# Layer norm 3: rows 0 and 1 normalised by VectorE in one operation each

## The chip, the cores and the metric

One core of a Trainium2 chip runs the whole kernel. Its engines work side by side, each through its own queue in order: TensorE (PE: matmuls and transposes, results in PSUM banks), ScalarE (ACT), VectorE (DVE), GpSimd (POOL, which does not read PSUM in this kernel) and SyncE (SP, which issues most transfers). An instruction that needs another engine's result waits on a semaphore, and everything behind it on its engine waits too. The metric is the device time of one execution in microseconds, lower is better.

## What is computed

Two residual blocks, four layers, each behind a layer norm without scale or shift, on x of 2 x 256 rows by 512:

```
x = x + xattn0(layernorm(x), ctx)   # both sides rounded to 0..255, then a matmul per batch
x = x + ffn0(layernorm(x))          # dense 512x512 + 8 experts of rank 16, top 2 by a small router
x = x + xattn1(layernorm(x), ctx)   # Q, K projections with bias, softmax, attn @ ctx
x = x + ffn1(layernorm(x))          # dense 512x512 + bias + 16 summed updates of rank 16

layernorm(x) = (x - mean(x)) / sqrt(var(x) + 1e-5)
```

## The kernel before

The 512 rows are four row tiles t = 0..3 of 128 (two per batch, TPB = 2). Nothing loops at run time: the program of each engine is written out by hand, and its order is the order of the Python calls. Matmuls that need full precision are made of three passes over a high part (rounded, made by ScalarE) and a low part (the rest, made by VectorE or GpSimd): names end in `_h` and `_l`, helpers in `_high` and `_low`.

A layer norm LN1 to LN4 takes the same road per row tile: VectorE takes `bn_stats` (`row_statistics`, L712) and `bn_aggr`, adds epsilon (`moments`, L721, variance in `ve`); GpSimd takes the inverse root (`inverse_root`, L321, into `rstd`) and the factor -mean * rstd (`norm_rows`, L329, into `nmr`); ScalarE applies both in one activation (`normalised`, L508, into `y`). TensorE turns y by four 128 x 128 transposes (`turn`, L1081), ScalarE evacuates the high part (`yT_evac`, L514) and VectorE the low part (`rows_low`, L781). LN1 alone goes another way: statistics of x, GpSimd's `affine`, and a rounding on ScalarE and VectorE (`rows_scaled` L470, `l0_round` L744); the context is scaled by ScalarE and rounded by VectorE in four pieces (`ctx_scaled` L478, `ctx_round` L749).

Around LN3: `lora` ends row tile t's second layer, `x2` (L904) adds it to `res`. TensorE then has `key_bias` (L1028, L1030; it needs `vu_l`, made by VectorE's `vu_low`, L736), `query_bias` (13 small matmuls, L1020 and L1021), the turns of rows 0 and 1, the last three fold matmuls (L1131), and `queries` (L1156, L1157 with yT_h, L1160 with yT_l). `queries(0, (0, 1, 2))` needs yT_h and yT_l of rows 0 and 1; the turns of rows 2 and 3 come behind it. `scores(2)` needs all eight pieces of `cT_l`, which GpSimd makes (`cT_low`, L343), as it does `ctx_l` (`ctx_low`, L343) and the products y * u (`shift_products`, L376).

Semaphores count: `y_ready` one per activation of LN2 to LN4, `nmr_ready` one per factor, `rstd_ready` one per root (the seventh and eighth are those of LN3's rows 0 and 1).

Of the kernel before, what the change touches and what calls it, by code (L numbers as in the profile page):

```python
# [89 lines left out]
def two_blocks(nc, x_d, ctx_d, ctxT_d, wq_d, wk_d, wT_d, la_d, lb_d, w1T_d, a_d, b_d, bias_d, vecs_d, out_d):  # L90
    es = ExitStack()
    with es:
# [116 lines left out]
        def V(name, rows=slice(0, P)):  # L209
# [3 lines left out]
            ones_filled id_ready rstd_ready vq_ready vq_p0 vq_r vq_p1 vq_p2 vu_ready vu_hi vu_lo ones_rounded cq_ready la_lo wT_lo eb_ready ctx_lo cT_lo weff_lo shift_prod resb_ready  # L213
            x_u ctx_u m_hi u_sb aqT_ready la_hi wT_hi ctx_hi cT_hi yT_hi tmp_sb hr_ready gex_ready
            ea_hi eb_hi lb_hi ea_lo eb_lo lb_lo tmpT_hi tmpT_lo fold_sb weff_hi q_hi shift_sum probs p_hi
# [12 lines left out]
        LN1, LN2, LN3, LN4 = (i * NT for i in range(4))  # L228
        YT = {LN2: 0, LN3: NT, LN4: 2 * NT}
        half = [(b, slice(h * CT // 2, (h + 1) * CT // 2)) for b in range(BATCH) for h in range(2)]  # L230

# [3 lines left out]

        ROUTER_ROOT = 5
        AQT_BANK, L0_BANK = 4, (7, 5, 7, 5)
        SB_BANK = 6
# [62 lines left out]
        def _(pool):  # L301
# [69 lines left out]
            def shift_products(t):  # L371

                pool.wait_ge(S["y_ready"], NT + t + 1)
                if t >= 1:
                    pool.wait_ge(S["shift_sum"], t)
                nc.gpsimd.tensor_tensor(prod[:], y[t][:], u_bc[:], ALU.mult).then_inc(S["shift_prod"], 1)  # L376
# [27 lines left out]
            low("eb_hi", 2, "eb_lo", eb_l[:, 1, :], eb[:, 1, :], eb_h[:, 1, :])  # L404
            low("lb_hi", 1, "lb_lo", lb_l[:], lb[:], lb_h[:])
            vq_rest(0)
            ctx_low(0)
            ctx_low(1)
            cT_low(0)
            cT_low(1)  # L410
            vq_rest(1)
            norm_rows(LN3, 1)
            norm_rows(LN3 + 1, 1)
            cT_low(2)
# [11 lines left out]
            cT_low(5)  # L426
            cT_low(6)
            cT_low(7)
            weff_sum(2)
            ctx_low(2)  # L430
            weff_low(0)
            ctx_low(3)
            ctx_low(4)
# [7 lines left out]
            pool.wait_ge(S["d_bias"], 16)  # L441
            norm_rows(LN4 + 0, 1)
            biased(0)
            norm_rows(LN4 + 1, 1)
            biased(1)
            norm_rows(LN4 + 2, 1)
            biased(2)
            norm_rows(LN4 + 3, 1)
            biased(3)

        @block.scalar
        def _(act):
# [49 lines left out]
            def normalised(ln, t):  # L502

                i = ln + t
                act.wait_ge(S["nmr_ready"], YT[ln] + t + 1)
                if ln == LN4:
                    act.wait_ge(S["shift_prod"], t + 1)
                nc.scalar.activation(y[t][:], res[:, t, :], ACT.Identity, bias=nmr[:, i:i + 1], scale=rstd[:, i:i + 1])\  # L508
                    .then_inc(S["y_ready"], 1)
# [53 lines left out]
            act.wait_ge(S["d_la"], 16)  # L563
            nc.scalar.copy(la_h, la).then_inc(S["la_hi"], 1)
            act.wait_ge(S["d_wT"], 16)
            wT_high(0)
            aqT_evac(1)
            wT_high(1)
# [12 lines left out]
            for r in range(RT):  # L581
                nc.scalar.copy(ea_h[:, r, :], ea[:, r, :]).then_inc(S["ea_hi"], 1)
            normalised(LN2, 2)
            tmp_evac(1)
            normalised(LN2, 3)
            yT_evac(LN2, 2)
# [21 lines left out]
            for i in range(2):  # L608
                act.wait_ge(S["tmpT_done"], i + 1)
                nc.scalar.copy(tmpT_h[:, 2 * i:2 * i + 2, :], bank[TMP_BANK[i]][:, 0:2 * P].rearrange("p (t n) -> p t n", t=2))\  # L610
                    .then_inc(S["tmpT_hi"], 1)
            vq_part(1)
            cT_high(2)
            cT_high(3)
            fold_evac(0)
            cT_high(4)
# [3 lines left out]
            fold_evac(1)  # L620
            normalised(LN3, 0)
            fold_evac(2)
            normalised(LN3, 1)
            yT_evac(LN3, 0)
# [20 lines left out]
            q_evac(1)  # L645
            weff_high(0)
            weff_high(1)
            softmax(0)
            softmax(1)
            p_evac(0)  # L650
            softmax(2)
            weff_high(2)
# [15 lines left out]
        def _(dve):  # L668
# [106 lines left out]
            def res_statistics(ln, t, written):  # L775
                dve.wait_ge(S[written], t + 1)
                row_statistics(ln + t, res[:, t, :])

            def rows_low(ln, t):
                dve.wait_ge(S["yT_hi"], YT[ln] + t + 1)  # L780
                tt(yT_l[:, :, t, :], bank[TILE_BANK[t]][:].rearrange("p (k t) -> p k t", k=KT),  # L781
                   yT_h[:, :, t, :].bitcast(F32), ALU.subtract).then_inc(S["yT_lo"], 1)
# [13 lines left out]
            l0_round(0)  # L796
            l0_round(1)
            l0_row_statistics(2)
            ctx_round(1)
            l0_row_statistics(3)  # L800
# [66 lines left out]
            for t in range(NT):  # L867
# [4 lines left out]
            ts(gd[:, 2:3], gmax[:, 2, 1:2], gmax[:, 2, 0:1], None, ALU.subtract).then_inc(S["gd_ready"], 1)  # L872
            ts(gd[:, 3:4], gmax[:, 3, 1:2], gmax[:, 3, 0:1], None, ALU.subtract).then_inc(S["gd_ready"], 1)
            own.need(own.n)
            tt(oh[:], iota_at.unsqueeze(1).unsqueeze(1).to_broadcast([P, NT, TOP, EXPERTS]),
               gidx[:, :, 0:TOP].unsqueeze(3).to_broadcast([P, NT, TOP, EXPERTS]), ALU.is_equal).then_inc(S["onehot"], 1)
            dve.wait_ge(S["gex_ready"], 2)
            inverse = own.mark(nc.vector.reciprocal(rden[:], gden[:]))
# [49 lines left out]
            def out(i):  # L928
                t, cols = outs[i]
                dve.wait_ge(S["resb_ready"], t + 1)  # L930
                dve.wait_ge(S["fin_done"], i + 1)
                tt(res[:, t, cols], bank[FIN_BANK[i]][:, cols], resb[:, t, cols], ALU.add).then_inc(S["out_ready"], 1)
            x2(0)
            res_statistics(LN3, 0, "x2_ready")
            x2(1)
            moments((LN3 + 0,))
            res_statistics(LN3, 1, "x2_ready")
            moments((LN3 + 1,))
            x2(2)
            vu_low()  # L940
            res_statistics(LN3, 2, "x2_ready")
            x2(3)
            rows_low(LN3, 0)
            rows_low(LN3, 1)
            res_statistics(LN3, 3, "x2_ready")
            moments((LN3 + 2, LN3 + 3))
            query_bias()
            rows_low(LN3, 2)
# [9 lines left out]
            row_max(2)  # L958
            p_low(0)
            p_low(1)  # L960
            row_max(3)
            x3(0)
# [22 lines left out]
        def _(pe):  # L985
# [81 lines left out]
            def turn(ln, t):  # L1067

                pe.wait_ge(S["y_ready"], YT[ln] + t + 1)
                if ln == LN4 and t < 2:  # L1070
# [143 lines left out]
            sums(1)  # L1214
            sums(2)
            sums(3)
            quantised(2)
            quantised(3)
# [27 lines left out]
            main(3, range(3, KT))  # L1246
            fold(0, range(3, 6))
            fold(1, range(4))
            turn_experts(0)
            turn_experts(1)  # L1250
            ins.then_inc(S["cnt_done"], 1)
            lora(0)
# [5 lines left out]
            fold(3, range(3))  # L1258
            key_bias()
            query_bias()  # L1260
            turn(LN3, 0)
            turn(LN3, 1)
# [85 lines left out]
```

## Time and profile before

| | |
|---|---|
| median of 3 runs | 110.28 us (109.79 to 110.62) |
| the profiled execution: own time | 109.73 us |
| its span, first to last instruction | 107.9 us |
| busy, TensorE / VectorE / ScalarE / GpSimd | 95% / 65% / 58% / 67% of the span |
| granted TensorE clock | 1.00 |

Rows of a timeline give the start in us from the span's start, the duration in us, engine, line, operation, out<-in by the program's names, partitions x elements and type, and how many are merged in the row. In brackets: how long the engine sat idle before it, and what released it. An operation's start is the earlier one's start plus its step; durations of neighbours overlap by some 0.07 us on VectorE and ScalarE and more on TensorE, whose ends are modelled.

### The profile page before, as it was taken

How to read it: one execution, taken by the hardware profiler on the slowest of the kernel's cores; microseconds unless marked ns; L12 is line 12 of the kernel's file. 1: busy time of each engine (PE TensorE's matmuls, PEld its weight loads, DVE VectorE, ACT ScalarE, POOL GpSimd, SP SyncE). 2: the span in 40 equal slices, each digit the busy share in tenths (PEclk: the TensorE clock that was granted, in tenths of full speed). 3: DMA queues.
4: the chain of work that ended last, by engine and by line, in shares of the span. 5: the costliest groups of instructions: out<-in, count | busy, mean ns of one | idle time of the engine just before them, and what ended most of it. 6: DMA issues, size and time to landing. Idle time of an engine off the chain costs nothing.

```text
span 107.9 us, 1704 instructions
## 1 busy us (share of the span) xinstructions
PE 103.0 (95%) x581; PEld 80.0 (74%) x581; DVE 69.9 (65%) x197; ACT 62.3 (58%) x115; POOL 72.7 (67%) x84
## 2 busy tenths in 40 slices
PE   6999999999999999989979999999999999999990
PEld 6844345455988987768769999888888888888890
DVE  0196699998997988859953171563506893952741
ACT  3103698698996739189875799952470444253100
POOL 4002406459899889996999779999999875284000
DMA  2999999999950040000000000000000000000072
GB/s 63 287 357 352 377 394 417 405 427 407 425 222 6 0 97 3 6 0 0 0 0 0 9 0 0 0 0 0 0 0 6 0 3 0 0 0 0 9 283 97
DMA packets 4712, 12.55 MB, mean 116 GB/s; under 512 B 608, under 2 KB 1632, under 8 KB 4192
## 3 DMA queue, kind: packets, MB, share of 16 engines
q1 hardware_dynamic: 4416, 11.99, 29.6%
q10 hardware_dynamic: 288, 0.46, 1.4%
q8 instruction: 4, 0.07, 0.3%
q14 instruction: 4, 0.03, 0.1%
HBM read 11.40 MB, written 1.05 MB: 115 GB/s over the span
## 4 chain that ended last, share of the span: by engine, by line
PE 82%; DMA 5%; ACT 3%; DVE 2%; SPq 2%; POOL 2%; issue 1%; DVEq 0%; POOLq 0%
PE bank L992 14%; PE bank L994 14%; PE bank L993 14%; DMA x<-in_x 5%; PE bank L1010 5%; PE bank L1081 5%; PE bank L1131 4%; PE bank L1156 4%; PE bank L1160 4%; PE bank L1157 4%; PE bank L1057 3%; PE bank L1096 2%; PE bank L1179 2%; PE bank L1047 2%; PE bank L1099 2%; ACT qi L470 1%
## 5 line engine op out<-in xcount | busy, mean ns | idle before, releaser
L321 POOL TENSOR_TENSOR rstd<-ve,mhalf 128x2 f32<-128x2 f32 (+1 forms) x13 | 8.7, 667 | 20.1 <-DVE nmean L732 8.2
L781 DVE TENSOR_TENSOR yT_l<-bank,yT_h 128x512 fp32r<-128x512 f32 x12 | 8.1, 689 | 11.3 <-ACT yT_h L514 11.3
L1010 PE MATMUL bank<-wk,wq 128*128 128x512 f32 x32 | 14.6, 597 | 0.0
L508 ACT ACTIVATE y<-res,nmr,rstd 128x512 f32<-128x512 f32 x12 | 9.6, 817 | 5.1 <-POOL nmr L329 5.1
L514 ACT CAST yT_h<-bank 128x512 fp32r<-128x512 f32 x12 | 6.8, 588 | 7.6 <-PE bank L1081 7.4
L343 POOL TENSOR_TENSOR ctx_l<-ctx,ctx_h 128x512 fp32r<-128x512 f32 x8 | 10.3, 1309 | 0.0
L1010 PEld LDWEIGHTS bank<-wk,wq 128*128 128x128 f32 x32 | 5.8, 190 | 6.0 <-issue 5.5
L343 POOL TENSOR_TENSOR cT_l<-cT,cT_h 128x512 fp32r<-128x512 f32 x8 | 10.1, 1290 | 0.0
L1156 PE MATMUL bank<-yT_h,m_h 128*128 128x256 f32 x32 | 8.2, 288 | 0.6 <-ACT yT_h L514 0.6
L478 ACT ACTIVATE cu<-ctx,vecs,con 128x1024 int32<-128x1024 f32 x4 | 4.9, 1237 | 6.5 <-DMA ctx<-in_ctx 6.5
L712 DVE BATCH_NORM_STATS2 st<-res 128x6 f32<-128x512 f32 x12 | 8.1, 687 | 0.2
L1157 PE MATMUL bank<-yT_h,m_l 128*128 128x256 f32 x32 | 8.0, 283 | 0.0
L992 PE MATMUL bank<-weff_h,yT_h 128*128 128x512 f32 (+1 forms) x20 | 7.2, 362 | 0.0
L994 PE MATMUL bank<-weff_h,yT_l 128*128 128x512 f32 (+1 forms) x20 | 7.0, 349 | 0.0
L993 PE MATMUL bank<-weff_l,yT_h 128*128 128x512 f32 (+1 forms) x20 | 7.0, 348 | 0.0
L1156 PEld LDWEIGHTS bank<-yT_h,m_h 128*128 128x128 f32 x32 | 6.1, 192 | 1.0 <-ACT u_bc L626 1.0
L1081 PE MATMUL bank<-ident,y 128*128 128x128 f32 x48 | 6.8, 274 | 0.0
L992 PE MATMUL bank<-wT_h,yT_h 128*128 128x512 f32 x16 | 6.7, 418 | 0.0
L992 PE MATMUL bank<-ctx_h,p_h 128*128 128x512 f32 x16 | 6.5, 409 | 0.0
L1081 PEld LDWEIGHTS bank<-ident,y 128*128 128x128 f32 x48 | 5.7, 142 | 1.1 <-ACT y L508 0.4
L992 PE MATMUL bank<-cT_h,q_h 128*128 128x512 f32 x16 | 6.3, 396 | 0.0
L994 PE MATMUL bank<-wT_h,yT_l 128*128 128x512 f32 x16 | 6.3, 392 | 0.0
(175 smaller groups left out, 296.3 us busy)
## 6 DMA issues: line engine op xcount, KB each, us to landing
ctx<-in_ctx SPq DMA_DIRECT2D x4, 512.0 KB, 8.8
cT<-in_ctxT SPq DMA_DIRECT2D x2, 1024.0 KB, 12.5
x<-in_x SPq DMA_DIRECT2D x2, 512.0 KB, 7.2
wT<-in_wT SPq DMA_DIRECT2D x1, 1024.0 KB, 12.9
w1T<-in_w1T SPq DMA_DIRECT2D x1, 1024.0 KB, 14.2
wq<-in_wq SPq DMA_DIRECT2D x3, 256.0 KB, 6.7
wk<-in_wk SPq DMA_DIRECT2D x3, 256.0 KB, 7.2
out<-res SPq DMA_DIRECT2D x3, 256.0 KB, 2.0
```

What stands on the lines that cost most here:

```text
L321: nc.gpsimd.tensor_tensor(rstd[:, i:i + n], ve[:, i:i + n], mhalf[:, 0:n], ALU.pow)\
L343: nc.gpsimd.tensor_tensor(lo, raw, hi.bitcast(F32), ALU.subtract).then_inc(S[lo_sem], 1)
L508: nc.scalar.activation(y[t][:], res[:, t, :], ACT.Identity, bias=nmr[:, i:i + 1], scale=rstd[:, i:i + 1])\
L712: made[i] = own.mark(nc.vector.bn_stats(st[:, i, :], row))
L781: tt(yT_l[:, :, t, :], bank[TILE_BANK[t]][:].rearrange("p (k t) -> p k t", k=KT), yT_h[:, :, t, :].bitcast(F32), ALU.subtract).then_inc(S[ ...
L992: mm(out, sh, mh, start=first and i == 0, stop=False)
L993: mm(out, sh, ml, start=False, stop=False)
L994: ins = mm(out, sl, mh, start=False, stop=last and i == n - 1)
L1010: ins = mm(bank[m][:], wq[:, k, m * P:(m + 1) * P], wk[:, k, :], start=k == 0, stop=k == KT - 1)
L1081: ins = nc.tensor.transpose(to[:, k * P:(k + 1) * P], y[t][:, k * P:(k + 1) * P], ident[:])
L1156: mm(to, m_h[:, k, cols], high[:, k, :], start=k == 0, stop=False)
L1157: mm(to, m_l[:, k, cols], high[:, k, :], start=False, stop=False)
```

## The change

VectorE normalises row tiles 0 and 1 of LN3 itself, by one `tensor_scalar` each (`normalised_early`: subtract the mean, multiply by rstd), as soon as GpSimd's root is there, and reports on a new semaphore `y_early`. ScalarE's two activations and GpSimd's two factors for these rows are gone; counts on `y_ready` and `nmr_ready` shrink by two (`YS`). `turn` and `shift_products` of these rows wait for `y_early`. Beside that, calls are put in another order on all engines but SyncE. The diff, cut to its core, with the hunks of GpSimd first, then ScalarE, VectorE and TensorE:

```
+        YS = {LN2: 0, LN3: NT - TPB, LN4: 2 * NT - TPB}
+        ROOTS_LN3 = 7
...
             def shift_products(t):
-                pool.wait_ge(S["y_ready"], NT + t + 1)
+                if t < TPB:
+                    pool.wait_ge(S["y_early"], t + 1)
+                else:
+                    pool.wait_ge(S["y_ready"], YS[LN3] + t + 1)
...
-            norm_rows(LN3, 1)
-            norm_rows(LN3 + 1, 1)
+            inverse_root(LN3, 1)
+            inverse_root(LN3 + 1, 1)
...
             cT_low(6)
+            ctx_low(2)
+            ctx_low(3)
             cT_low(7)
...
             def normalised(ln, t):
-                act.wait_ge(S["nmr_ready"], YT[ln] + t + 1)
+                act.wait_ge(S["nmr_ready"], YS[ln] + t + 1)
...
             fold_evac(1)
-            normalised(LN3, 0)
             fold_evac(2)
-            normalised(LN3, 1)
             yT_evac(LN3, 0)
...
+            def normalised_early(t):
+                dve.wait_ge(S["rstd_ready"], ROOTS_LN3 + t)
+                i = LN3 + t
+                ts(y[t][:], res[:, t, :], mv[:, i, 0:1], rstd[:, i:i + 1], ALU.subtract, ALU.mult).then_inc(S["y_early"], 1)
...
             l0_round(1)
+            ctx_round(1)
             l0_row_statistics(2)
-            ctx_round(1)
             l0_row_statistics(3)
...
             def turn(ln, t):
-                pe.wait_ge(S["y_ready"], YT[ln] + t + 1)
+                if ln == LN3 and t < TPB:
+                    pe.wait_ge(S["y_early"], t + 1)
+                else:
+                    pe.wait_ge(S["y_ready"], YS[ln] + t + 1)
...
```

Other calls that change places: GpSimd's `lb_l` piece goes behind `vq_rest(0)` and `ctx_low(0)`; each second `norm_rows` of LN4 goes ahead of a `biased`; ScalarE's `aqT_evac(1)` goes ahead of `wT_high(0)`, `normalised(LN2, 3)` ahead of `tmp_evac(1)`, `fold_evac(0)` ahead of two `cT_high`, `softmax(0)` ahead of `weff_high(1)`, `softmax(2)` ahead of `p_evac(0)`; VectorE's one-hot compare (L875) goes ahead of the last gate difference (L873), `row_max(3)` ahead of `p_low(1)`; TensorE's `quantised(2)` goes ahead of `sums(3)`. The line that signals `cnt_done` moves in the text but belongs to the same matmul.

VectorE in layer norm 1, rows of x and pieces of the context (`cu`, `cq`), before:

```order
L744 TENSOR_SCALAR qb<-qi_104 128x512
L712 BN_STATS st<-x 128x6
L749 TENSOR_SCALAR cq<-cu_85 128x1024
L712 BN_STATS st<-x 128x6
L696 SCALAR_TENSOR_TENSOR vq<-wk,vecs,vq 128x512
```

and of the change:

```order
L747 TENSOR_SCALAR qb<-qi_104 128x512
L752 TENSOR_SCALAR cq<-cu_85 128x1024
L715 BN_STATS st<-x 128x6 x2
L699 SCALAR_TENSOR_TENSOR vq<-wk,vecs,vq 128x512
```

The second rounding of the context moved ahead of the statistics of row tile 2.

TensorE at the start of layer norm 3 (`vu_h`, `vu_l`: key bias; `vq_p`, `bdot`: query bias; `y_95`, `y_96`: y of row tiles 0 and 1), before:

```order
L1028 MATMUL bank<-vu_h,ones_r 128x512
L1030 MATMUL bank<-vu_l,ones_r 128x512
L1020 MATMUL bank<-ones_b,vq_p 128x1 x12
L1021 MATMUL bank<-bdot,ones 128x1
L1081 MATMUL bank<-ident,y_95 128x128 x4
L1081 MATMUL bank<-ident,y_96 128x128 x4
L1131 MATMUL bank<-eb_h,ea_h 128x512
```

and of the change:

```order
L1038 MATMUL bank<-vu_h,ones_r 128x512
L1040 MATMUL bank<-vu_l,ones_r 128x512
L1094 MATMUL bank<-ident,y_95 128x128 x4
L1030 MATMUL bank<-ones_b,vq_p 128x1 x12
L1031 MATMUL bank<-bdot,ones 128x1
L1094 MATMUL bank<-ident,y_96 128x128 x4
L1144 MATMUL bank<-eb_h,ea_h 128x512
```

The turn of row tile 0 moved ahead of the query bias.

VectorE in layer norm 3, from the second row tile's variance on (`res<-bank,sa,res` is x2), before; `vu_l` stands here behind x2 of row tile 2:

```order
L721 TENSOR_SCALAR ve<-mv 128x1
L904 SCALAR_TENSOR_TENSOR res<-bank,sa,res 128x512
L736 TENSOR_TENSOR vu_l<-vu,vu_h 128x512
L712 BN_STATS st<-res 128x6
L904 SCALAR_TENSOR_TENSOR res<-bank,sa,res 128x512
L781 TENSOR_TENSOR yT_l<-bank,yT_h 128x4x128 x2
L712 BN_STATS st<-res 128x6
L718 BN_AGGR mv<-st 128x2 x2
```

and of the change, where `vu_l` has gone ahead of x2 of row tile 0:

```order
L724 TENSOR_SCALAR ve<-mv 128x1
L785 TENSOR_SCALAR y_95<-res,mv,rstd 128x512
L912 SCALAR_TENSOR_TENSOR res<-bank,sa,res 128x512
L785 TENSOR_SCALAR y_96<-res,mv,rstd 128x512
L789 TENSOR_TENSOR yT_l<-bank,yT_h 128x4x128
L715 BN_STATS st<-res 128x6
L761 TENSOR_SCALAR cvec<-bank 128x5
L912 SCALAR_TENSOR_TENSOR res<-bank,sa,res 128x512
L789 TENSOR_TENSOR yT_l<-bank,yT_h 128x4x128
L715 BN_STATS st<-res 128x6
```

The two normalisations came in, and the first yT_l moved ahead of the statistics of row tile 2 and of x2 of row tile 3.

## Rows read from the trace of the kernel before

**Rows 1.** The page, busy us (share of the span) and instructions per engine.

```profile
PE 103.0 (95%) x581; PEld 80.0 (74%) x581; DVE 69.9 (65%) x197; ACT 62.3 (58%) x115; POOL 72.7 (67%) x84
```

**Rows 2.** Timeline of VectorE, layer norm 1 (start, us, engine, line, operation).

```profile
13.95 0.70 DVE L712 BATCH_NORM_STATS2 st<-x 128x6 f32<-128x512 f32 x1
14.62 0.69 DVE L749 TENSOR_SCALAR cq<-cu 128x1024 bf16<-128x1024 int32 x1
15.23 0.69 DVE L712 BATCH_NORM_STATS2 st<-x 128x6 f32<-128x512 f32 x1
```

**Rows 3.** Timeline of ScalarE, from layer norm 1 to layer norm 2.

```profile
13.36 1.23 ACT L478 ACTIVATE cu<-ctx,vecs,con 128x1024 int32<-128x1024 f32 x1
...
24.51 0.81 ACT L508 ACTIVATE y<-res,nmr,rstd 128x512 f32<-128x512 f32 x1 [0.49 <-POOL nmr L329]
```

**Rows 4.** Timeline of TensorE at the start of layer norm 2.

```profile
25.49 1.25 PE L1081 MATMUL bank<-ident,y 128*128 128x128 f32 x8
26.86 0.38 PE L1096 MATMUL bank<-la_hl,yT_h 128*128 128x320 f32 x1
```

**Rows 5.** DMA issues between 5.2 and 5.7 us (xcount, KB, us from issue to landing).

```profile
x<-in_x SPq DMA_DIRECT2D x1, 512.0 KB, 8.8
```

**Rows 6.** Timeline of SyncE, the same stretch.

```profile
5.15 0.58 SPq L267 DMA_DIRECT2D x<-in_x  x1
```

**Rows 7.** Timeline of TensorE, layer norm 3.

```profile
52.25 0.39 PE L1028 MATMUL bank<-vu_h,ones_r 128*128 128x512 f32 x1
52.59 0.50 PE L1030 MATMUL bank<-vu_l,ones_r 128*128 128x512 f32 x1
...
53.47 1.07 PE L1081 MATMUL bank<-ident,y 128*128 128x128 f32 x8
...
54.61 0.39 PE L1131 MATMUL bank<-eb_l,ea_h 128*128 128x512 f32 x1
54.84 0.40 PE L1131 MATMUL bank<-eb_h,ea_l 128*128 128x512 f32 x1
55.85 0.36 PE L1156 MATMUL bank<-yT_h,m_h 128*128 128x256 f32 x1 [0.61 <-ACT yT_h L514]
...
56.89 0.64 PE L1160 MATMUL bank<-yT_l,m_h 128*128 128x256 f32 x4
...
60.25 1.03 PE L1081 MATMUL bank<-ident,y 128*128 128x128 f32 x8
```

**Rows 8.** Timeline of ScalarE, layer norm 3.

```profile
54.14 0.59 ACT L514 CAST yT_h<-bank 128x512 fp32r<-128x512 f32 x1 [0.61 <-PE bank L1081]
...
55.10 0.60 ACT L514 CAST yT_h<-bank 128x512 fp32r<-128x512 f32 x1
...
58.72 1.52 ACT L508 ACTIVATE y<-res,nmr,rstd 128x512 f32<-128x512 f32 x2 [0.31 <-POOL nmr L329]
```

**Rows 9.** Timeline of VectorE, layer norm 3.

```profile
51.20 0.74 DVE L904 SCALAR_TENSOR_TENSOR res<-bank,sa,res 128x512 f32<-128x512 f32 x1
51.86 0.68 DVE L736 TENSOR_TENSOR vu_l<-vu,vu_h 128x512 fp32r<-128x512 f32 x1
...
55.74 0.69 DVE L781 TENSOR_TENSOR yT_l<-bank,yT_h 128x512 fp32r<-128x512 f32 x1 [0.28 <-ACT yT_h L514]
56.35 0.68 DVE L712 BATCH_NORM_STATS2 st<-res 128x6 f32<-128x512 f32 x1
```

**Rows 10.** Line L693: xcount, duration ns min/median/max, first and last start us, form.

```profile
L693 DVE TENSOR_SCALAR vq<-wk,vecs x1: 479/479/479, 6.2 to 6.2; 128x512 f32<-128x512 f32 x1
```

**Rows 11.** Line L321, GpSimd's root, columns as in rows 10.

```profile
L321 POOL TENSOR_TENSOR rstd<-ve,mhalf x13: 550/690/1135, 10.2 to 96.1; 128x2 f32<-128x2 f32 x7, 128x1 f32<-128x1 f32 x6
```

**Rows 12.** Timeline of GpSimd ahead of the scores.

```profile
66.55 3.82 POOL L343 TENSOR_TENSOR cT_l<-cT,cT_h 128x512 fp32r<-128x512 f32 x3
```

**Rows 13.** Timeline of TensorE, first matmul of scores(2).

```profile
73.79 0.39 PE L992 MATMUL bank<-cT_h,q_h 128*128 128x512 f32 x1
```

**Rows 14.** Line L875, the one-hot compare, columns as in rows 10.

```profile
L875 DVE TENSOR_TENSOR oh<-bank,gidx x1: 214/214/214, 43.1 to 43.1; 128x64 bf16<-128x64 f32 x1
```

More of the change, by code:

```diff
@@ L213, in two_blocks @@
             ones_filled id_ready rstd_ready vq_ready vq_p0 vq_r vq_p1 vq_p2 vu_ready vu_hi vu_lo ones_rounded cq_ready la_lo wT_lo eb_ready ctx_lo cT_lo weff_lo shift_prod resb_ready
-            x_u ctx_u m_hi u_sb aqT_ready la_hi wT_hi ctx_hi cT_hi yT_hi tmp_sb hr_ready gex_ready
+            y_early x_u ctx_u m_hi u_sb aqT_ready la_hi wT_hi ctx_hi cT_hi yT_hi tmp_sb hr_ready gex_ready
             ea_hi eb_hi lb_hi ea_lo eb_lo lb_lo tmpT_hi tmpT_lo fold_sb weff_hi q_hi shift_sum probs p_hi
@@ L404, in _ @@
             low("eb_hi", 2, "eb_lo", eb_l[:, 1, :], eb[:, 1, :], eb_h[:, 1, :])
-            low("lb_hi", 1, "lb_lo", lb_l[:], lb[:], lb_h[:])
             vq_rest(0)
             ctx_low(0)
+            low("lb_hi", 1, "lb_lo", lb_l[:], lb[:], lb_h[:])
             ctx_low(1)
@@ L427, in _ @@
             cT_low(6)
+            ctx_low(2)
+            ctx_low(3)
             cT_low(7)
             weff_sum(2)
-            ctx_low(2)
             weff_low(0)
-            ctx_low(3)
             ctx_low(4)
@@ L442, in _ @@
             norm_rows(LN4 + 0, 1)
+            norm_rows(LN4 + 1, 1)
             biased(0)
-            norm_rows(LN4 + 1, 1)
             biased(1)
             norm_rows(LN4 + 2, 1)
+            norm_rows(LN4 + 3, 1)
             biased(2)
-            norm_rows(LN4 + 3, 1)
             biased(3)
@@ L564, in _ @@
             nc.scalar.copy(la_h, la).then_inc(S["la_hi"], 1)
+            aqT_evac(1)
             act.wait_ge(S["d_wT"], 16)
             wT_high(0)
-            aqT_evac(1)
             wT_high(1)
@@ L583, in _ @@
             normalised(LN2, 2)
+            normalised(LN2, 3)
             tmp_evac(1)
-            normalised(LN2, 3)
             yT_evac(LN2, 2)
@@ L612, in _ @@
             vq_part(1)
+            fold_evac(0)
             cT_high(2)
             cT_high(3)
-            fold_evac(0)
             cT_high(4)
@@ L646, in _ @@
             weff_high(0)
+            softmax(0)
             weff_high(1)
-            softmax(0)
             softmax(1)
+            softmax(2)
             p_evac(0)
-            softmax(2)
             weff_high(2)
@@ L872, in _ @@
             ts(gd[:, 2:3], gmax[:, 2, 1:2], gmax[:, 2, 0:1], None, ALU.subtract).then_inc(S["gd_ready"], 1)
-            ts(gd[:, 3:4], gmax[:, 3, 1:2], gmax[:, 3, 0:1], None, ALU.subtract).then_inc(S["gd_ready"], 1)
             own.need(own.n)
@@ L876, in _ @@
                gidx[:, :, 0:TOP].unsqueeze(3).to_broadcast([P, NT, TOP, EXPERTS]), ALU.is_equal).then_inc(S["onehot"], 1)
+            ts(gd[:, 3:4], gmax[:, 3, 1:2], gmax[:, 3, 0:1], None, ALU.subtract).then_inc(S["gd_ready"], 1)
             dve.wait_ge(S["gex_ready"], 2)
@@ L932, in out @@
                 tt(res[:, t, cols], bank[FIN_BANK[i]][:, cols], resb[:, t, cols], ALU.add).then_inc(S["out_ready"], 1)
+            vu_low()
             x2(0)
@@ L938, in _ @@
             moments((LN3 + 1,))
+            normalised_early(0)
             x2(2)
-            vu_low()
+            normalised_early(1)
+            rows_low(LN3, 0)
             res_statistics(LN3, 2, "x2_ready")
+            query_bias()
             x2(3)
-            rows_low(LN3, 0)
             rows_low(LN3, 1)
@@ L946, in _ @@
             moments((LN3 + 2, LN3 + 3))
-            query_bias()
             rows_low(LN3, 2)
@@ L959, in _ @@
             p_low(0)
+            row_max(3)
             p_low(1)
-            row_max(3)
             x3(0)
@@ L1215, in _ @@
             sums(2)
+            quantised(2)
             sums(3)
-            quantised(2)
             quantised(3)
@@ L1247, in _ @@
             fold(0, range(3, 6))
+            ins.then_inc(S["cnt_done"], 1)
             fold(1, range(4))
@@ L1250, in _ @@
             turn_experts(1)
-            ins.then_inc(S["cnt_done"], 1)
             lora(0)
@@ L1259, in _ @@
             key_bias()
+            turn(LN3, 0)
             query_bias()
-            turn(LN3, 0)
             turn(LN3, 1)
```

## The prediction, made before the change was timed

> **What bounds the kernel now.** I read the page's busy times first: TensorE is busy 103.0 of 107.9 us, no other engine over 73 [rows 1]. So a change pays only where TensorE stands still or is handed its work late. TensorE's timeline has two such places that this change touches, and each is read from the engines that feed it.
>
> The first is the start of layer norm 2. The eight transposes of rows 0 and 1 begin at 25.49, the first router matmul at 26.86 [rows 4]; the transposes of row 0 wait for y by ScalarE, whose first activation starts at 24.51, released by GpSimd's factor [rows 3]. Behind that stands VectorE's run of statistics and roundings of layer norm 1. In it statistics of row 2 run at 13.95, the second rounding of the context at 14.62, statistics of row 3 at 15.23 [rows 2], and from there to the statistics of layer norm 2 VectorE has no idle mark. Whatever is lost there arrives at 24.51 in full. The rounding could not have begun sooner: it reads what ScalarE writes from 13.36 for 1.23 us, so until 14.59 [rows 3].
>
> The second is layer norm 3. TensorE begins the two bias matmuls at 52.25 and 52.59, 0.34 apart where its steady step is 0.23 (54.61 to 54.84) [rows 7]: the second waits for vu_l, which VectorE starts at 51.86 [rows 9]. Then come query_bias, eight transposes from 53.47, three fold matmuls, and an idle stretch until the queries start at 55.85, released by the second yT_h of ScalarE [rows 7, 8]. The fold's last matmul starts at 54.84 and takes a step of 0.23, so TensorE stands still for 55.85 - 55.07 = 0.78 us. With the 0.11 of vu_l that is all the change can win here: 0.89.
>
> **The change, first part: layer norm 1.** The context rounding now stands ahead of the statistics of row 2. VectorE cannot start it before ScalarE ends at 14.59, so it starts at 14.62 as before, and both statistics follow where one did. The former work of 13.95 to 14.62 is idle time, and all behind the pair moves by one statistics step. From 14.62 the rounding holds VectorE 0.61 (to 15.23) [rows 2], and a statistics step is of the same size, 0.60. So y of row 0 starts at 25.11 instead of 24.51, ends 0.81 later at 25.92 [rows 3], and the transposes, which had 0.1 to spare at 25.49, start at 25.98: **+0.5** on TensorE, with the router at 27.35 [rows 4].
>
> The bound from the other side is a transfer. The second half of x is issued at 5.15 [rows 6] and lands 8.8 later [rows 5], at 13.95, which is exactly when the statistics of row 2 start. The old order waits for that landing, the new one does not. If in other executions it lands later by L, the kernel before has lost L as well, and the exchange costs 0.5 - L: between 0 and 0.5. I take 0.5, the value of the trace.
>
> **Second part: layer norm 3.** In the clock of before, vu_l is early and the second bias matmul runs at 52.48, so the transposes of row 0 can start at 52.71. Is y there? The new operation is one tensor_scalar from SBUF to SBUF; its nearest rows are the two of line L693, of the same shape and type with one scalar factor instead of two, 0.48 each (one is shown) [rows 10]. Below they bound it; above, the 0.74 that x2 takes at 51.20 [rows 9]. vu_l now stands ahead of the rows and costs at most its 0.68. So row 0 is normalised from 51.20 + 0.68 = 51.88 to 52.36 (52.62 at the upper bound), ahead of 52.71. x2 of row 2 holds VectorE 0.66, so row 1 is normalised from 52.94 to 53.42. GpSimd's root for it takes 0.55 [rows 11] and lies beside the first normalisation and x2 (1.06). Removed on ScalarE: two activations of 0.8, no longer ahead of its yT_h; removed on GpSimd: two factors.
>
> Transposes of row 0 take 0.45 (eight from 53.47 to 54.38), query_bias 0.54 (0.88 between 52.59 and 53.47, less 0.34). So row 1 is turned at 53.70, early enough after 53.42, ScalarE evacuates it 0.67 later (as 53.47 to 54.14) at 54.37, is done at 54.97, and the queries start 0.15 later: 55.12 [rows 7, 8]. That is 0.73 earlier.
>
> But most of it is given back one step on. The queries need yT_l of both rows 1.04 after their start (55.85 to 56.89) [rows 7], so at 56.16. VectorE now does after yT_h of row 0 (53.97): yT_l 0.61 [rows 9], statistics 0.6, the small cvec 0.1, x2 of row 3 0.66, and only then yT_l of row 1, 0.69. It ends at 56.64. Before, x2 of row 3 and those statistics were done in the idle time ahead, and yT_l ended at 55.74 + 0.69 = 56.43 [rows 9], in time for 56.89. So TensorE stops again, until about 56.7: the gain is 56.89 - 56.7 = **0.2**, with bounds of 0 (VectorE 0.2 slower) and 0.73.
>
> Rows 2 and 3 hold just: their statistics now start at 56.56 instead of 56.35 [rows 9], y of row 3, which ended at 60.24 [rows 8], ends at 60.45, and is asked for at 60.25 - 0.2 + 0.45 = 60.50 [rows 7].
>
> GpSimd's root shows what sharing can do: 13 of them take 0.55 at the least, 0.69 in the median, 1.135 at the most [rows 11]. The Trainium skill, "GPSIMD Engine Reference", section "Key points", says that GpSimd shares its SBUF interfaces with VectorE and contends with its operations in a two-port mode or with two SBUF inputs. By that rule the new normalisations could each hold a GpSimd start, here on the way to y of rows 2 and 3: 1.135 - 0.69 = 0.44, of which 0.05 is covered, so the sum would be up to 0.4 higher. By the median row nothing is added, and I add nothing.
>
> **Moved at no price.** The one-hot compare now precedes the last gate difference, which delays the routing weights by up to that compare's 0.21 [rows 14]; ten matmuls between the counts and the transposes of the weights hide it; uncovered, 0.2. aqT's copy ahead of a cast, and the first fold copy ahead of casts of cT: ScalarE has the same sum, and the casts' readers on GpSimd come later. lb_l behind two GpSimd operations: its reader is TensorE's lora, several us later. The softmax, p and weff swaps, and biased behind the next factor: TensorE has no idle mark from 56 to the end, and none of these results is asked for within an operation's length; a miss costs one operation, 0.6 to 1.3. sums(3) behind a quantised step delays a 4-column read only.
>
> **Sum.** 0.5 - 0.2 = +0.3 us. Against the profiled execution's own 109.73 that is 110.03; the median of the runs is 0.55 above that execution, so 110.28 + 0.3 = **110.6**.
>
> **Rivals.**
> A. The exchange in layer norm 1 costs nothing, because x lands 0.5 or more later in most executions. For it: landing and start coincide at 13.95 [rows 2, 5, 6], so the old order has no slack. Against: the median execution must be late by half a microsecond in this transfer alone. 110.28 - 0.2 = 110.1.
> B. yT_l of row 1 is in time, the 0.73 stays: it needs VectorE 0.5 faster between 53.97 and 56.64, where it has five operations of known length. +0.5 - 0.73: 110.05. With A, 109.55.
> C. Slower: GpSimd becomes the bound at scores(2). cT_l's last piece ended at 66.55 + 3.82 = 70.37 [rows 12] and was needed at 73.79 [rows 13]. Two ctx_l pieces of 1.27 now stand ahead: 72.9, against 73.59; of 3.4 us 0.7 remain. It decides once GpSimd is over 0.7 late: each held start costs 0.44, so four of them (1.76) stall TensorE by 1.1: 110.6 + 1.1 = 111.7. Against: its three pieces there take 1.27 each, unheld.
>
> **How the numbers follow.** The forecast (0.5 lost, 0.2 won) has 0.52, with its own range of 110.2 to 111.0; A 0.22, B 0.11, A with B 0.06, C 0.06, the rest 0.03. The range must hold the forecast, A and B (0.85): from 110.05 to the forecast with no gain, 110.8. The runs before lie 0.4 to each side of their middle, so **109.7 to 111.2**. A change of 1% (1.1 us) is about what a measurement of this kernel can tell from none. Faster by more (under 109.18): A with B and a low draw, and half the rest, 0.06. Slower by more (over 111.38): C and a little, 0.07. Within 1%: 0.87.
>
> **What would show it.** Right, if VectorE stands idle ahead of the second rounding near 13.9 and TensorE's first router matmul comes at 27.3; if the queries start some 0.7 earlier than that shift alone would give, and an idle mark by yT_l appears at their first low matmul. Wrong, if the router matmul stays at 26.9 (A), if that low matmul runs unstopped (B), or if scores(2) waits for GpSimd (C). A normalisation longer than 0.74 would break the second part; so would one waiting for its root.

## The result, and the profile after

The changed kernel takes 111.2 us (median of 36 runs, 110.19 to 112.79) against 110.02 for the kernel before, run beside it (36 runs, 109.57 to 110.89). The ratio is 1.0086 with a 95% interval of 1.0067 to 1.0105: **slower by 0.95 us** (0.0086 x 110.02). It leaves out the seven runs of the changed kernel that lie over 1.5% above its fastest, and so is smaller than that of these two medians. The profiled execution took 111.39 us (its span is 109.6), 1.66 us over that of before (109.73). The forecast was 110.6, so +0.3, with a range of 109.7 to 111.2. The sign is right, the time stands at the upper end of the range, and the loss is three times the forecast's.

The page's busy line of the changed kernel answers to [rows 1]: TensorE and VectorE are busier by 0.4 and 1.9 us, and the waits of TensorE (engine, line, what it waited for, us in total, times, longest) name two that the kernel before does not have, for VectorE's y and for ScalarE's.

```profile
PE 103.4 (94%) x581; PEld 80.3 (73%) x581; DVE 71.8 (66%) x199; ACT 61.0 (56%) x113; POOL 73.3 (67%) x82
```

```profile
PE bank L1094 <- DVE y L785: 0.8, 1, 0.8
PE bank L1049 <- DVE qb L747: 0.7, 2, 0.5
PE bank L1094 <- ACT y L513: 0.6, 1, 0.6
```

**Layer norm 1.** The timeline of VectorE, answering to [rows 2], shows the exchange as it was expected: 0.70 idle until ScalarE has `cu`, the rounding at 14.54, both statistics behind it.

```profile
12.84 0.99 DVE L747 TENSOR_SCALAR qb<-qi 128x512 bf16<-128x512 int32 x2
14.54 0.69 DVE L752 TENSOR_SCALAR cq<-cu 128x1024 bf16<-128x1024 int32 x1 [0.70 <-ACT cu L483]
15.14 1.28 DVE L715 BATCH_NORM_STATS2 st<-x 128x6 f32<-128x512 f32 x2
```

What was not expected comes 3 us later. GpSimd's two affines (`aff`, one column each) take 2.16 us; in the kernel before the same pair takes 1.17. First the timeline of GpSimd, changed kernel and then before, next VectorE's and ScalarE's of the changed kernel, last TensorE's:

```profile
18.46 2.16 POOL L340 TENSOR_SCALAR aff<-nmean,rstd,vecs 128x1 f32<-128x1 f32 x2
```

```profile
17.95 1.17 POOL L338 TENSOR_SCALAR aff<-nmean,rstd,vecs 128x1 f32<-128x1 f32 x2
```

```profile
18.87 1.28 DVE L752 TENSOR_SCALAR cq<-cu 128x1024 bf16<-128x1024 int32 x2
20.07 0.42 DVE L747 TENSOR_SCALAR qb<-qi 128x512 bf16<-128x512 int32 x1
21.50 0.43 DVE L747 TENSOR_SCALAR qb<-qi 128x512 bf16<-128x512 int32 x1 [1.01 <-ACT qi L475]
```

```profile
20.65 0.81 ACT L475 ACTIVATE qi<-x,aff,rstd 128x512 int32<-128x512 f32 x1 [1.00 <-POOL aff L340]
```

```profile
26.87 1.37 PE L1094 MATMUL bank<-ident,y 128*128 128x128 f32 x8 [0.59 <-ACT y L513]
28.30 0.38 PE L1109 MATMUL bank<-la_hl,yT_h 128*128 128x320 f32 x1
```

The second affine ends only when both roundings of the context (18.87 to 20.15) and the rounding of x behind them (20.07 to 20.49) are done: 18.46 + 2.16 = 20.62. ScalarE waits for it 1.00, VectorE behind ScalarE 1.01, TensorE 0.59, and the first router matmul starts at 28.30 instead of 26.86 [rows 4]. Counted from VectorE's pair of `qb` that is 28.30 - 12.84 = 15.46 against 26.86 - 12.92 = 13.94: 1.52 later, not 0.5.

**Layer norm 3.** The timeline of VectorE, answering to [rows 9], and that of GpSimd over the same stretch:

```profile
48.93 1.40 DVE L739 TENSOR_TENSOR vu_l<-vu,vu_h 128x512 fp32r<-128x512 f32 x1
...
53.57 0.54 DVE L785 TENSOR_SCALAR y<-res,mv,rstd 128x512 f32<-128x512 f32 x1
54.02 0.74 DVE L912 SCALAR_TENSOR_TENSOR res<-bank,sa,res 128x512 f32<-128x512 f32 x1
54.69 1.36 DVE L785 TENSOR_SCALAR y<-res,mv,rstd 128x512 f32<-128x512 f32 x1
55.97 0.68 DVE L789 TENSOR_TENSOR yT_l<-bank,yT_h 128x512 fp32r<-128x512 f32 x1
```

```profile
47.27 2.51 POOL L345 TENSOR_TENSOR cT_l<-cT,cT_h 128x512 fp32r<-128x512 f32 x2
49.74 1.61 POOL L360 TENSOR_TENSOR vq_p<-vq,vq_p 128x512 bf16<-128x512 f32 x1
...
53.73 0.79 POOL L323 TENSOR_TENSOR rstd<-ve,mhalf 128x1 f32<-128x1 f32 x1 [0.46 <-DVE ve L724]
54.49 3.94 POOL L345 TENSOR_TENSOR cT_l<-cT,cT_h 128x512 fp32r<-128x512 f32 x3
```

Two equal operations, 0.54 and 1.36: the second starts when GpSimd has just begun a cT_l piece. `vu_l`, 0.68 before, takes 1.40 in its new place, where it too meets one. Operations that read a PSUM bank, as x2 and yT_l, have their old lengths beside the same pieces, and so have the statistics (0.68 at 56.57), which read one tensor in SBUF. TensorE pays at the turn of row 1 (rows answering to [rows 7]):

```profile
54.17 0.65 PE L1094 MATMUL bank<-ident,y 128*128 128x128 f32 x4
...
56.10 0.66 PE L1094 MATMUL bank<-ident,y 128*128 128x128 f32 x4 [0.78 <-DVE y L785]
...
57.52 0.35 PE L1169 MATMUL bank<-yT_h,m_h 128*128 128x256 f32 x1
...
58.62 0.39 PE L1173 MATMUL bank<-yT_l,m_h 128*128 128x256 f32 x1
...
62.08 0.49 PE L1094 MATMUL bank<-ident,y 128*128 128x128 f32 x3
```

Since the two executions are shifted against each other by layer norm 1, I count this part from TensorE's first lora matmul, at 46.89 before and 48.37 after. The queries start 57.52 - 48.37 = 9.15 behind it, before 55.85 - 46.89 = 8.96; the turn of row 2 comes 13.71 behind it against 60.25 - 46.89 = 13.36, and the span ends 61.2 behind it against 61.0. So layer norm 3 does not win 0.2: it loses 0.35 up to the turn of row 2, of which 0.2 is left at the end.

### The profile page after: what moved, and what is told of

Read it like the earlier page. It is cut to its first block, busy times and chain, and to the rows that moved or that the text cites. A ratio compares the mean times of both kernels' runs of the same rounds, so it can differ in the third digit from the quotient of the medians.

```text
span 109.6 us, 1702 instructions
## 1 busy us (share of the span) xinstructions
PE 103.4 (94%) x581; PEld 80.3 (73%) x581; DVE 71.8 (66%) x199; ACT 61.0 (56%) x113; POOL 73.3 (67%) x82
## 4 chain that ended last, share of the span: by engine, by line
PE 65%; DVE 14%; DMA 5%; ACT 5%; POOL 5%; issue 2%; SPq 2%; DVEq 0%; POOLq 0%
PE bank L1002 14%; PE bank L1004 14%; PE bank L1003 13%; DMA x<-in_x 5%; DVE st L715 5%; PE bank L1094 4%; PE bank L1169 4%; PE bank L1173 4%; PE bank L1170 3%; PE bank L1144 3%; POOL aff L340 3%; PE bank L1109 2%; ACT qi L475 2%; POOL rstd L323 2%; DVE res L912 2%
## 5 line engine op out<-in xcount | busy, mean ns | idle before, releaser
L1020 PE MATMUL bank<-wk,wq 128*128 128x512 f32 x32 | 14.6, 599 | 0.0
L513 ACT ACTIVATE y<-res,nmr,rstd 128x512 f32<-128x512 f32 x10 | 7.8, 812 | 5.2 <-POOL nmr L331 5.2
```

The costliest lines, as they stand in the source:

```text
L1020: ins = mm(bank[m][:], wq[:, k, m * P:(m + 1) * P], wk[:, k, :], start=k == 0, stop=k == KT - 1)
```

## The experiments

Theory: in both parts an operation of VectorE or GpSimd is held by one of the other engine that runs at the time, in layer norm 1 the affine, in layer norm 3 `vu_l` and the second normalisation; without these holds the prediction's own sum is right. Rivals: the exchange is free or dear by the landing of x; the normalisations wait for their roots or for x2; and whatever is won at the queries is given back behind them.

**1. The change without the exchange in layer norm 1.**

```diff
-            ctx_round(1)
             l0_row_statistics(2)
+            ctx_round(1)
```

> The change, with the statistics of row 2 of layer norm 1 ahead of the context rounding again. In the changed kernel's profile the first router matmul came 1.44 us later than before (28.30 against 26.86), and the queries 1.67 later (57.52 against 55.85). Theory: the 1.44 belongs to the exchange, 0.6 by its place and the rest because GpSimd's second affine then took 1.84 us beside two roundings of VectorE; undone, the router matmul is back at 26.9 and the kernel at before plus 0.0 to 0.3, what layer norm 3 loses. The prediction's sizes: 0.5 less than the change, that is before plus 0.4. Rival: the exchange costs nothing, the loss lies in layer norm 3, and the time stays at before plus 1.0.

110.41 against 110.29 us on the same chip, ratio 1.0015 (0.998 to 1.005). So the exchange carries most of the loss: 1.0086 - 1.0015 = 0.0071, or 0.78 us. In the trace `vu_l` takes 1.43 and the second normalisation 1.36 again, and the span ends 61.2 behind the first lora matmul, the 0.2 over before that the changed kernel shows. (Run 3 has 61.2 as well; runs 2, 11 and 12, with the layer norm 3 of before, have 60.9 to 61.0.) The holds in layer norm 3 don't depend on the exchange.

**2. The exchange alone,** the same two lines turned round in the kernel before.

> The kernel before with that exchange as its only edit. Theory: plus 1.0 to 1.4 us, the router matmul near 28.2, GpSimd's second affine of layer norm 1 over 1.5 us long. The prediction's size: plus 0.5, with the affine as short as before (0.85). Rival, the exchange is hidden by a late landing of x: plus 0.

110.63 against 110.29, ratio 1.0026 (0.9994 to 1.0058). Its trace shows the pair of affines at 2.16 us and `vu_l` at 0.68, so the long affine comes with the exchange alone. The interval left open whether the loss is 0 or 0.6, so the same kernel was timed again (run 11).

**3. The changed kernel, where VectorE's third and fourth rounding wait for the last affine.**

```diff
             base(1)
+            dve.wait_ge(S["aff_ready"], NT)
             ctx_round(2)
```

> The change with one wait added: VectorE starts the third context rounding only when both of GpSimd's second pair of affines are written. Theory: the affine is held by the roundings, which read and write SBUF at the same time; with the wait it takes 0.33 instead of 1.84, the last rounding of x starts about 0.7 earlier, and the time is 0.7 less than the change's, before plus 0.3. Rival: the affine's length has another cause, its time stays above 0.8, and the wait costs VectorE what it waits: before plus 1.0 to 1.3.

111.0 against 110.29, ratio 1.0054 (1.0024 to 1.0083). The affines are down to 0.66 for both:

```profile
18.65 0.66 POOL L340 TENSOR_SCALAR aff<-nmean,rstd,vecs 128x1 f32<-128x1 f32 x2
```

It is 0.0032, or 0.35 us, under the changed kernel's ratio, but the intervals overlap.

**4. The changed kernel, where GpSimd starts no cT_l piece until both rows are normalised.**

```diff
             inverse_root(LN3 + 1, 1)
+            pool.wait_ge(S["y_early"], TPB)
```

> The change with one wait added: GpSimd starts its next cT_l piece only when both new normalisations are done. Theory: the normalisation of row 1, 1.36 us in the changed kernel's profile, was held by a cT_l piece of GpSimd that ran from 54.49 to 55.76; with the wait it takes about 0.5, TensorE's stop of 0.8 ahead of the turn of row 1 is gone, and the kernel is up to 0.8 faster than the change, less what GpSimd's later start costs at y of rows 2 and 3 (up to 0.7). Rival: the operation with two scalar factors is that long by itself: no change in its length, and 0 to 0.7 slower than the change.

Slower than before, 111.79 against 110.29, ratio 1.0118 (1.0062 to 1.0174), which is no gain on the changed kernel's 1.0086, and yet the clearest trace of the series. VectorE's and TensorE's timelines:

```profile
54.04 0.54 DVE L786 TENSOR_SCALAR y<-res,mv,rstd 128x512 f32<-128x512 f32 x1
...
55.16 0.54 DVE L786 TENSOR_SCALAR y<-res,mv,rstd 128x512 f32<-128x512 f32 x1
```

```profile
57.18 0.36 PE L1170 MATMUL bank<-yT_h,m_h 128*128 128x256 f32 x1
...
58.62 0.62 PE L1174 MATMUL bank<-yT_l,m_h 128*128 128x256 f32 x3 [0.25 <-DVE yT_l L790]
...
62.72 1.36 PE L1095 MATMUL bank<-ident,y 128*128 128x128 f32 x8 [0.49 <-ACT y L514]
```

Both normalisations take 0.54. The queries start 57.18 - 48.83 (its first lora matmul) = 8.35 behind lora, 0.61 earlier than before, and the idle mark by yT_l that was forecast appears at the first low matmul. That matmul comes 58.62 - 48.83 = 9.79 behind lora against 56.89 - 46.89 = 10.00 before: the forecast's 0.2. Then the turns of rows 2 and 3 wait 0.49 for y: GpSimd, kept waiting, makes their root later. In this execution the affine happened to be held by one rounding only (1.16 for the pair, as before), and the first router matmul came at 28.77, 14.46 behind the `qb` pair at 14.31. That is 0.52 over the 13.94 of before: the exchange's price without the longer hold, and the prediction's 0.5.

**5. The kernel before with the turn of row 0 ahead of the query bias,** that move alone.

```diff
             key_bias()
-            query_bias()
             turn(LN3, 0)
+            query_bias()
```

> The kernel before with one edit on TensorE: the turn of row 0 of layer norm 3 stands ahead of query_bias, as in the change; ScalarE still normalises both rows. Theory: the win of layer norm 3 lies in this move, because y of row 0 was ready at 52.35 and its turn began at 53.47; the queries start about 0.5 earlier, ScalarE's second activation (until 53.54) then bounds its yT_h, yT_l is in time, and the kernel is 0.3 to 0.5 faster than before. Rival: without the normalisation on VectorE ScalarE is the bound and the queries start at most 0.1 earlier: within 0.1 of before.

109.97 against 110.16, ratio 0.999 (0.9956 to 1.0024). In the trace the idle 0.61 ahead of the queries is gone, they start 55.48 - 47.08 = 8.40 behind lora (8.96 before), and the span ends 0.4 earlier. The runs cannot tell 0.4 us, so it stays a reading of one trace. But what the normalisation on VectorE was meant to bring at the queries, this move of TensorE brings alone.

**6. The changed kernel without the exchange, `vu_l` behind the first normalisation.**

```diff
-            vu_low()
             x2(0)
...
             normalised_early(0)
+            vu_low()
             x2(2)
```

> The change without the exchange of layer norm 1, and with vu_low behind the first normalisation instead of ahead of x2 of row 0. Theory: ahead of x2 it took 1.40 us in every profile of the change, because a cT_l piece of GpSimd was running; moved, it takes 0.7, and the first normalisation starts about 1.3 earlier against the lora matmuls. Against the change without the exchange the kernel is 0 to 0.5 faster, since the second normalisation may be held still. Rival: vu_low's length does not come from GpSimd's running piece: it stays at 1.4.

109.72 against 110.16, ratio 0.9981 (0.9948 to 1.0014): the lowest median of the series and under the changed kernel's interval, but not shown to be faster than the kernel before. VectorE:

```profile
51.26 0.54 DVE L785 TENSOR_SCALAR y<-res,mv,rstd 128x512 f32<-128x512 f32 x1
51.71 0.69 DVE L739 TENSOR_TENSOR vu_l<-vu,vu_h 128x512 fp32r<-128x512 f32 x1
52.31 0.75 DVE L912 SCALAR_TENSOR_TENSOR res<-bank,sa,res 128x512 f32<-128x512 f32 x1
52.97 0.85 DVE L785 TENSOR_SCALAR y<-res,mv,rstd 128x512 f32<-128x512 f32 x1
```

`vu_l` now starts ahead of the cT_l piece instead of behind one and takes 0.69, and the second normalisation comes so late beside its piece (52.18 to 53.54) that 0.85 is left of the 1.36. The queries start 8.35 behind lora, with a mark of 0.2 by yT_l, and in this one trace the span ends 60.7 behind lora against 61.0.

**7 and 8. GpSimd's root for rows 2 and 3 ahead of its third cT_l piece,** once with the holds removed (run 7: the edits of 4 and 6, and statistics of row 2 and x2 of row 3 ahead of both yT_l, cvec behind the variances), once with the edit of 5 alone (run 8).

```diff
             cT_low(3)
+            norm_rows(LN3 + TPB, TPB)
             cT_low(4)
...
             shift_products(0)
-            norm_rows(LN3 + TPB, TPB)
```

> The change without the exchange of layer norm 1 and without what held its normalisations: vu_low behind the first of them, GpSimd's cT_l pieces behind a wait for both, GpSimd's root and factors of rows 2 and 3 ahead of one cT_l piece and of the products, and VectorE's statistics of row 2 and x2 of row 3 ahead of the two yT_l. Theory: the queries start 0.7 earlier than before relative to the lora matmuls, with no stop at yT_l, and y of rows 2 and 3 is in time: 0.5 to 0.9 faster than before. Rival: something else bounds layer norm 3, and the time is that of before.

> The kernel before with the turn of row 0 ahead of query_bias, and GpSimd's root and factors of rows 2 and 3 ahead of one cT_l piece and of the products. Theory: as the first of these two alone, and y of rows 2 and 3, which would be asked for 0.5 earlier, is no longer late: 0.5 to 0.7 faster than before. Rival: GpSimd then waits for VectorE's variance of row 3, its pieces come later, and the shift products or cT_l are late for the scores: 0 to 1 slower than the move of the turn alone.

Both lose 2.7 us by the ratio: 113.11 against 110.16 (1.0247, 1.0198 to 1.0295) and 113.16 (1.0249, 1.0194 to 1.0303). In run 7 the normalisations take 0.54 and 0.54, the queries start 8.21 behind lora, the first low matmul 1.02 later without a mark: the holds are gone and yT_l is in time. But the turns of rows 2 and 3 then wait 2.6 us for y (the wait in TensorE's list, then ScalarE's timeline):

```profile
PE bank L1095 <- ACT y L514: 2.6, 1, 2.6
```

```profile
61.09 0.63 ACT L545 ACTIVATE prod<-prod 128x512 f32<-128x512 f32 x1 [5.13 <-POOL prod L381]
61.63 0.19 ACT L545 ACTIVATION_READ_ACCUMULATOR prod<-prod 128x1 f32 x1
61.72 1.50 ACT L514 ACTIVATE y<-res,nmr,rstd 128x512 f32<-128x512 f32 x2
```

The root and its factors are there by 58.6; the activations that need them stand in ScalarE's queue behind a sum that waits for GpSimd's product, which the move has made late. Run 8's trace has the same wait, 2.42.

**9. Run 7 with the root left where it was.**

> The changed kernel without the exchange in layer norm 1, with GpSimd held off its next cT_l piece until both rows are normalised, vu_l behind the first normalisation, and VectorE's older order behind them (statistics of row 2 and x2 of row 3 ahead of the two yT_l, cvec behind the variances). GpSimd's root for rows 2 and 3 stays where it was. Theory (only the held operations and the order behind them kept the second part from winning): the second normalisation takes 0.54, the first queries matmul comes 8.2 us after the first lora matmul (8.96 before), the first low matmul 1.0 behind it without an idle mark, the turn of row 2 near 12.6 (13.36 before), and the median is 0.5 to 0.6 us under the kernel before. Rival (the row's gain is always given back behind, here by y of rows 2 and 3): the queries are as early, but the turn of row 2 or 3 waits for y, and the median is within 0.2 us of before.

110.38 against 110.07, ratio 1.0007 (0.9969 to 1.0046): the rival's result. The second normalisation takes 0.54, the queries start 8.21 behind lora and the low matmul follows unstopped, all as the theory says, and then 0.84, more than the 0.75 won, goes at the next turns:

```profile
60.39 1.36 PE L1095 MATMUL bank<-ident,y 128*128 128x128 f32 x8 [0.84 <-ACT y L514]
```

```profile
53.44 3.78 POOL L345 TENSOR_TENSOR cT_l<-cT,cT_h 128x512 fp32r<-128x512 f32 x3 [1.39 <-DVE y L786]
57.18 1.29 POOL L381 TENSOR_TENSOR prod<-y,u_bc 128x512 f32<-128x512 f32 x1
58.44 0.69 POOL L323 TENSOR_TENSOR rstd<-ve,mhalf 128x2 f32<-128x2 f32 x1
```

GpSimd stands idle 1.39 for the normalisation; then three pieces and a product without a gap come ahead of the root for rows 2 and 3. The wait that frees VectorE is paid here.

**10. Run 7 with ScalarE's sum of the first product behind the high parts of rows 2 and 3.**

```diff
             yT_evac(LN3, 1)
             fold_evac(3)
-            shift(0)
             normalised(LN3, 2)
...
             yT_evac(LN3, 3)
+            shift(0)
             shift(1)
```

> The kernel of the run that lost 3 us (GpSimd's root of rows 2 and 3 ahead of a cT_l piece and of the first product), with one edit: ScalarE sums the first product behind the high parts of rows 2 and 3 instead of ahead of their normalisations. Theory (those 3 us were ScalarE's queue: the normalisations of rows 2 and 3 stood behind a sum that waited for GpSimd's late product): the wait of 2.6 us ahead of the turns of rows 2 and 3 goes, and the median falls by 2 to 2.6 us, to 110.3 to 111. Rival (GpSimd itself is too late with that order): the wait moves to a reader of cT_l or of the products and the median stays above 112.

111.09 against 110.07, ratio 1.0092 (1.0059 to 1.0126), against 1.0247 in run 7: about 1.7 us are back, so the sum's place in ScalarE's queue had cost them. The turn of row 2 follows at 59.70 without a mark, 12.59 behind lora (13.36 before). The other 1.0 is lost further on, as the rival said, at a reader of cT_l:

```profile
74.96 0.47 PE L1003 MATMUL bank<-cT_h,q_h 128*128 128x512 f32 x1 [1.57 <-POOL cT_l L345]
```

In the kernel before GpSimd's last cT_l piece was done 3.4 us ahead of scores(2). The changed order has put two ctx_l pieces ahead of it, and the wait for y and the early root have taken the rest.

**11 and 12. The exchange alone once more, and with the roundings waiting for the affine** (the edits of 2, and of 2 with 3, in the kernel before; both on one chip).

> The kernel before with the exchange in layer norm 1 alone, timed once more, beside the next one on the same chip. Its earlier interval reached from 0 to +0.6 us, while its trace showed the router matmul 1.37 us late. Theory of the trace (0.5 for the order and up to 0.9 for the held affine, in most executions): +0.5 to +1.4 us. Rival (the second half of x lands later in most executions, which the new order doesn't wait for): 0 to +0.4 us.

> The same exchange alone, with VectorE's third and fourth rounding of the context made to wait for GpSimd's last affine, so that neither holds the other. Theory (the held affine is a part of the loss): affine 0.35 instead of 1.84, the router matmul 0.6 to 0.9 us earlier than in the exchange alone, and the median 0.3 to 0.8 us under it. Rival (the hold only shows in the profiled execution): the two agree within 0.2 us.

(The 1.37 in the expectation of run 11 should be 1.32: run 2's router matmul stands at 28.18, before's at 26.86.)

111.11 and 110.34 against 110.07: ratios 1.0086 (1.0051 to 1.0122) and 1.0027 (0.9998 to 1.0055). The wait takes 0.0059, or 0.65 us, off the exchange, and the intervals just touch. The trace of run 12 (GpSimd, TensorE) has the affines at 0.66, the router matmul 27.65 - 12.98 = 14.67 behind its `qb` pair: 0.73 over before, where the changed kernel is 1.52 over.

```profile
18.61 0.66 POOL L338 TENSOR_SCALAR aff<-nmean,rstd,vecs 128x1 f32<-128x1 f32 x2
```

```profile
27.65 0.38 PE L1097 MATMUL bank<-la_hl,yT_h 128*128 128x320 f32 x1
```

The exchange alone thus came out at +0.3 us in run 2 and at +0.95 in run 11. The traces give a reason why executions may differ. Four of them have the exchange without the wait, and the second affine took 1.84 us in two (the changed kernel, run 2), 0.85 in a third (run 4) and 1.43 in the fourth, run 11's own, the longest execution of that run (GpSimd, then VectorE):

```profile
20.23 1.74 POOL L338 TENSOR_SCALAR aff<-nmean,rstd,vecs 128x1 f32<-128x1 f32 x2
```

```profile
20.64 1.28 DVE L749 TENSOR_SCALAR cq<-cu 128x1024 bf16<-128x1024 int32 x2
21.84 0.42 DVE L744 TENSOR_SCALAR qb<-qi 128x512 bf16<-128x512 int32 x1
```

Here the affine ends at 21.97, just behind the second rounding. So it gets in behind the first of VectorE's three operations in a row (0.85), the second (1.43) or the third (1.84), and the router matmul follows: 29.65 - 14.60 = 15.05 behind the `qb` pair, 1.11 over before, which is run 4's 0.52 and the 0.58 by which this affine is longer. In the eight traces with the old order the affine took 0.84 to 0.85 each time. How often each happens with the exchange was not measured. The beginnings differ too: in runs 1, 4, 8 and 11 the `qb` pair stands at 14.2 to 14.6 instead of 12.8 to 13.2, in both orders, so a part of the spread of the times has nothing to do with the change.

No run has all at once: VectorE unheld, ScalarE's sum later and the cT_l pieces in their old order. That order would put the last piece 2 x 1.27 us earlier, more than the 1.57 waited in run 10. It was not tried, and whether this part can win at all stays open.

## Why the prediction came out as it did

**The exchange in layer norm 1, forecast +0.5: mis-sized.** The mechanism held: VectorE idle from 13.83 to 14.54, one statistics step late, all of it arriving at TensorE. Where the affine is held by one rounding, as before, the price is 0.52 (run 4). The step that failed is "all behind the pair moves by one statistics step": an operation behind the pair also grew longer. The second affine starts 0.1 us ahead of a rounding in both kernels, and VectorE's operations behind that start are the same; before, it ended with the first of them, in the changed kernel only after the third, 1.0 later. In the profiled execution the router matmul is therefore 0.52 + 1.0 = 1.52 late. In the runs the exchange costs 0.78 on the change's other parts, and 0.3 and 0.95 alone. An allowance for that hold was missing, though [rows 11] had one root of 1.135 beside a median of 0.69 as a warning. That VectorE's roundings hold the affine is shown by runs 3 and 12, where it takes 0.34 to 0.35 once they wait for it. Why it gets in later with the exchange stays open: from its start to the first rounding's it is 0.097 to 0.107 us in the eight traces of the old order and 0.089 to 0.093 in the four with the exchange, but 0.093 stands beside 0.85, 1.43 and 1.84 alike.

**Layer norm 3, forecast -0.2: +0.35 at the turn of row 2, +0.2 at the end.** Two steps failed. "vu_l ... costs at most its 0.68": it took 1.40. And the bounds of the normalisation, 0.48 to 0.74: alone it takes 0.54, within them, but the second took 1.36. From lora on, row 1 was to be ready at 53.42 - 46.89 = 6.53 and was ready at 56.04 - 48.37 = 7.67. Of these 1.14, 1.36 - 0.48 = 0.88 is its own length and the other 0.26 stands ahead of it, where `vu_l` is longer by 0.72. So TensorE stopped 0.78 at its turn, and the 0.73 at the queries became a loss of 0.2.

**What that hides.** With the holds removed the forecast's own steps come out: queries 0.61 to 0.75 earlier than before (runs 4 and 7, forecast 0.73), and a mark by yT_l at the first low matmul that leaves 0.2 (run 4). "Rows 2 and 3 hold just" was also right for the order as forecast, with so little to spare that in runs 4 and 9, where GpSimd waits, their y is 0.5 and 0.8 late.

**The rule on the shared port was weighed in one direction only.** The prediction asked what VectorE's new operations do to GpSimd's starts behind them, and added nothing. At those starts this was right: the root for rows 2 and 3 took 0.69, against 0.71 before. Ahead of them the root of row 1 took 0.79 beside the first normalisation, against 0.55. The rows also show the other direction: GpSimd's piece holds VectorE. From 54.49 it runs 1.27 us, to 55.76, and the normalisation that started at 54.69 ends at 56.04, 0.29 later; `vu_l` ends at 50.33, 0.55 behind the end of its piece at 49.78. The Trainium skill, "SBUF — State Buffer", section "SBUF: two separate sides", says that of a VectorE operation in a two-port mode or with two SBUF inputs and a GpSimd operation, whichever starts first has the shared pair of ports for its whole length and the other waits. By that rule a normalisation that starts behind a cT_l piece lasts until the piece's end and then its own rest; the trace agrees, with 1.36 against 0.54. For the affine the rows go another way than the starts: it is recorded 0.1 us ahead of the first rounding and still ends behind the first, the second or the third of VectorE's operations.

**Rival A** (the exchange is free) falls on run 11's 1.0051 to 1.0122 and on the 0.0071 between the changed kernel and run 1; run 2 alone would not have ruled it out. **Rival B** (yT_l in time) is not what the changed kernel does, but happened in runs 7, 9 and 10, with GpSimd waiting and another order on VectorE. **Rival C** (GpSimd the bound at scores(2)) did not happen: the last cT_l piece ends at 74.66, scores(2) starts at 75.60, and TensorE has no mark there. Of the 3.4 us of slack before, 0.94 was left (forecast 0.7), and run 10 used it up and waited 1.57. The other swaps were put at nothing; no new idle mark of TensorE stands by any of them, and from the first router matmul to the first lora matmul it is 20.03 before and 20.07 after.

**What luck did.** The time lies in the range, but at its edge, and both terms came out higher than forecast: 0.78 for 0.5, and in the trace a loss of 0.2 for a win of 0.2. The sum also started from 110.28, the median of three runs, while 36 runs of the same kernel had 110.02; from there the same sum gives 110.3 and a range that ends at 110.9, short of the measured 111.2.

## What to carry to other kernels

Before an operation is given to VectorE, or moved on it, look at what GpSimd runs at that minute, and the reverse: a `tensor_scalar` or a subtraction of two tensors, from SBUF to SBUF, that starts behind a GpSimd piece of 1.27 us is priced at its own time and up to the rest of that piece; one that reads PSUM, or the statistics of one SBUF tensor, at its own time alone. If a stall is to be filled, try first to move the waiting engine's own work into it, as the turn ahead of the query bias did here, in one trace, without any new operation. And a wait that protects one engine has to be paid on the other: look in each queue behind it, ScalarE's too, for what is asked for next.

## What the runs showed of the hardware

GpSimd's affine on one column took 0.33 to 0.35 us alone, 0.84 to 0.85 when it ended behind one rounding of 128x1024 on VectorE, 1.43 behind two and 1.84 behind two and a rounding of 128x512, all back to back, by single instructions of the traces. A `tensor_scalar` of 128x512 on VectorE, SBUF to SBUF, took 0.54 alone and 1.36 behind the start of a GpSimd piece; a subtraction of two SBUF tensors 0.68 and 1.40 to 1.44. The holds go both ways: the first normalisation, begun 0.16 ahead of GpSimd's root, kept its 0.54 while the root took 0.79 instead of 0.55; the second, begun 0.19 behind a piece, was the one held. And moved work met a hold at an instruction that the diff does not touch, the affine.
